# Four part loads of the dt and dt·x rows, and stores by groups of 32 channels, in a two-layer decoder with a Mamba scan

## The chip, the core and the metric

The kernel runs on one core of a Trainium2 chip. The metric is the device time of one execution in microseconds, for a batch of 32 sequences of 256 tokens by 256 features in float32.

## What is computed

For each sequence the reference runs six residual blocks, each followed by a layer normalisation: causal attention, an mLSTM, a gated feed-forward block, a Mamba block, cross attention and a block that attends over the better half of the tokens. Only the Mamba block matters here. Cut to its core, for one sequence of T = 256 steps, with 512 channels and 16 states per channel:

```python
xc = _silu(conv(xi) + conv_b)                       # [T, 512]
dt_lo, Bp, Cp = split(xc @ x_proj_w.T)              # Bp, Cp: [T, 16]
dt = softplus(dt_lo @ dt_proj_w.T + dt_proj_b)      # [T, 512]
A = -exp(A_log)                                     # [512, 16]
def step(h, (dt_t, B_t, C_t, x_t)):
    dA = exp(dt_t[..., None] * A)                   # [512, 16]
    dBx = dt_t[..., None] * B_t[None, :] * x_t[..., None]
    h = dA * h + dBx
    return h, sum(h * C_t[None, :], axis=-1)
y = (scan(step) + Dp * xc) * _silu(z)
out = y @ out_proj_w.T
```

## The kernel before

The batch is worked through one sequence (a row of the batch, called a sequence here) at a time, as a pipeline of phases: in a steady phase the engines work on the first layers of one sequence, the middle of the one before and the last layers of the one before that. One list, `ORDER`, names the steps of a phase; every engine walks through this list and does its share of each step, so each engine's order is fixed by it. Semaphores alone join the engines; there is no barrier between phases.

The Mamba scan is cut into 16 units `mamba_u0` to `mamba_u15`. A unit holds 128 channels (a channel tile `ct`, four of them, unit u has `ct = u // 4`) and four of the 16 states: partition 32·q + d holds state group q of channel d, for q = 0 to 3, and the free axis holds four groups g of 32 channels, 256 steps each. So the channel data dt and dt·x, which the matmuls and activations leave with 128 channels on the partitions (`dtF`, `cvF`), must be laid out again: channel 32·g + d of tile ct goes to partition d, free group g, and that block of 32 partitions stands four times, once for each q. This goes through HBM: the step `mamba_sp` stores `dtF` and `cvF` into the tensors `dt_rows` and `dx_rows`, of shape (1, 4 tiles, 32 d, 4 g, 256), and waits until all eight stores have landed (`rows_stored`). Then `rep(0)` and `rep(1)` load tiles 0 and 1 of both into the buffers `dtR` and `dxR`, two buffers each. The steps `mamba_y0` and `mamba_y1` call `rep(2)` and `rep(3)` once the first and the second tile are scanned. All of it is issued from SP, the sync engine, in its own order.

A unit is: on DVE (VectorE) `mamba_m`, line 1387, dBx = dxR · B, which for the first unit of a tile waits for `dx_loaded`; on ACT (ScalarE) `mamba_u`, line 1065, four activations dA = exp(dtR · A), which for the first unit of a tile wait for `dt_loaded`; on DVE `mamba_u`, line 1394, the scan; on DVE `mamba_c`, line 1400, the product with C; on PE (TensorE) `mamba_s`, line 691, the sum over states.

Around `mamba_sp`, the steps in the list are: `mamba_dt attn0_s3 mamba_sp xattn_x mlstm_c xattn_kv attn0_o0 attn0_t2 xattn_q attn0_t3 attn0_s4 attn0_s5 xattn_s0 xattn_s1 attn0_t4 attn0_s6 attn0_s7 attn0_t5 attn0_o1 mamba_m0 mamba_m1 mamba_u0 attn0_t6 attn0_t7 attn0_o2 mamba_c0 mamba_u1 xattn_t0 xattn_t1 attn0_o3 xattn_s2 xattn_s3 mamba_c1 mamba_s0 mamba_m2 attn0_out mamba_u2`. In these, `attn0_s` is a pair of heads' scores (PE, DVE maximum, ACT exponentials), `attn0_t` their transposes, `attn0_o` the product with the values (PE; an inverse on ACT, line 888; a product on DVE, line 1217), `attn0_out` the output projection (PE line 464; the residual add on DVE, line 1236), `xattn_s` the scores of cross attention (PE lines 721 and 726, DVE line 1442), `xattn_t` their transposes (PE line 736).

B and C rows take a similar way: `mamba_bc` stores them into `bc_rows`, and eight loads (line 1703), each into 32 partitions, bring them back.

Of the kernel before, what the change touches and what calls it, by code (L numbers as in the profile page):

```python
# [4 lines left out]
NB, T, D, P = 32, 256, 256, 128  # L5
# [7 lines left out]
JI = DI // P  # L13
NP = 4
# [4 lines left out]
CUT = 12  # L19
# [138 lines left out]
def build(nc, a, out):  # L158
# [3 lines left out]
    with ctx:  # L162
# [266 lines left out]
        with nc.Block() as block:  # L429
# [427 lines left out]
            def _(act):  # L857
                A = act.activation

                def run(steps, before, k):  # L860
                    sig, was = phases[k], phases[1 - k]
# [37 lines left out]
                    for s in steps:  # L899
# [19 lines left out]
                        elif s.startswith("attn0_s"):  # L919
# [4 lines left out]
                            d = pr[:, p % 2, :]  # L924
# [33 lines left out]
                        elif s.startswith("mlstm_p"):  # L958
                            q = int(s[7:])
# [3 lines left out]
                            d = pr[:, q % 2, :]  # L963
# [37 lines left out]
                        elif s.startswith("ffn0_c"):  # L1001
                            c = int(s[6:])
# [52 lines left out]
                        elif s.startswith("mamba_u"):  # L1055
                            u = int(s[7:])
                            k, ct, ng = nth(steps, u), u // NP, u % NP
                            if ng == 0:
                                act.wait_ge((sig if u < CUT else was)(f"dt_loaded{ct % 2}"), 16 * (ct // 2 + 1))
                            if k >= 2:  # L1060
                                act.wait_ge(sig("scanned"), k - 1)
                            elif made_units(before):
# [27 lines left out]
                        elif s.startswith("xattn_s"):  # L1090
                            u = int(s[7:])
# [9 lines left out]
                        elif s.startswith("xattn_t"):  # L1101
                            u = int(s[7:])
                            g, qt = u // 2, u % 2
# [72 lines left out]
            def _(dve):  # L1176
# [6 lines left out]
                def run(steps, before, k):  # L1183
# [35 lines left out]
                    for s in steps:  # L1219
# [156 lines left out]
                        elif s.startswith("mamba_m"):  # L1376
# [2 lines left out]
                            if u == 0:  # L1379
                                dve.wait_ge(sig("bc_loaded"), 128)  # L1380
                            if ng == 0:
                                dve.wait_ge((sig if u < CUT else was)(f"dx_loaded{ct % 2}"), 16 * (ct // 2 + 1))
                            if k >= 2:
                                dve.wait_ge(sig("y_summed"), k - 1)
                            elif made_units(before):
# [260 lines left out]
            @block.sync  # L1646
            def _(sp):
                def tiles(v):
                    return v.rearrange("b (t p) d -> p (b t) d", p=P)

                def of(v, b):
                    return tiles(v[b:b + 1, :, :] if isinstance(b, int) else v[bass.ds(b, 1), :, :])

                def run(steps, before, k, b, bb):

                    sig, was = phases[k], phases[1 - k]
                    past = Ring(before, was)
                    ring = Ring(steps, sig, past)

                    def rep(ct):  # L1660

                        for v, d, n in ((dtR, dtd, "dt"), (dxR, dxd, "dx")):
                            sp.dma_start(v[ct % 2], d[:, ct, :, :, :].to_broadcast([4, 32, 4, T]))\
                                .then_inc(sig(f"{n}_loaded{ct % 2}"), 16)

                    for s in steps:
                        if s == "turn":
                            if "ffn0_m0" in before:
                                sp.wait_ge(was("x0_ready"), 16)
                            if "moe_ln" in before:  # L1670
                                sp.wait_ge(was("stored"), 16)
                            sp.wait_ge(sig("passed"), 4)
                            sp.sem_clear(was.all)
                            sp.sem_inc(gate(1 - k), 1)
                        elif s == "attn0_x":
                            if "ffn0_ln" in before:
                                sp.wait_ge(was("statsF"), 4)
                            sp.dma_start(cF, of(a["ctx"], b)).then_inc(sig("cF_ready"), 16)
                        elif s == "mlstm_o1":

                            sp.wait_ge(sig("er_ready"), 1)
                            ring.made(sp, "acol")
                            sp.dma_start(wproj, a["wproj"]).then_inc(sig("wproj_ready"), 16)
                        elif s == "mlstm_mean":
                            ring.made(sp, "mO1")
                            sp.dma_start(wcols, a["wcols"]).then_inc(sig("wcols_ready"), 16)
                        elif s == "ffn0_m0":

                            sp.wait_ge(sig("ffn_pool"), 1)
                            sp.wait_ge(sig("ffn_pool"), 2)  # L1690
                            sp.wait_ge(sig("route_act"), 1)
                            ring.taken(sp, "x2T")
                            sp.dma_start(x0[:, :, :], of(a["x"], b + 1)).then_inc(sig("x0_ready"), 16)
                        elif s == "mamba_bc":

                            ring.taken(sp, "xdbl")
                            for i, r in enumerate((B_ROW, C_ROW)):
                                sp.dma_start(scratch[i, :, :, :, :].rearrange("a o b t -> (a o b) t"), xd[r:r + NS, :])\
                                    .then_inc(sig("bc_stored"), 16)
                            sp.wait_ge(sig("bc_stored"), 32)  # L1700
                            for i, v in enumerate((brep, crep)):
                                for q in range(NP):
                                    sp.dma_start(v[32 * q:32 * q + 32, :, :], scratch[i, q, :, :, :]
                                                 .to_broadcast([32, NP, T])).then_inc(sig("bc_loaded"), 16)
                        elif s == "mamba_sp":

                            for v, d, n, c in ((dtF, dtd, "dt", 2), (cvF, dxd, "dx", 3)):
                                sp.wait_ge(sig("mamba_dve"), c)
                                for ct in range(JI):
                                    sp.dma_start(d[0, ct, :, :, :].rearrange("d g t -> g d t"), v[:, ct, :])\  # L1710
                                        .then_inc(sig("rows_stored"), 16)
                            sp.wait_ge(sig("rows_stored"), 2 * JI * 16)
                            rep(0)
                            rep(1)
                        elif s in ("mamba_y0", "mamba_y1"):
                            ct = int(s[7:])
                            sp.wait_ge(sig("scanned"), nth(steps, NP * ct) + NP)
                            rep(ct + 2)
                        elif s == "xattn_c":
                            if "moe_t3" in before:  # L1720
                                past.made(sp, "fT3")
                            sp.dma_start(c4, of(a["ctx"], bb)).then_inc(sig("c4_ready"), 16)
                        elif s == "moe_ln":
                            sp.wait_ge(sig("xB_ready"), 4)
                            sp.dma_start(of(out, bb), x6[:, :, :]).then_inc(sig("stored"), 16)

                for n in W:
                    if n in ROWS:
                        sp.dma_start(W[n][:, :], a[n].to_broadcast([P, ROWS[n]])).then_inc(loaded, 16)
                    elif n != "cemb":  # L1730
                        v = W[n]
                        sp.dma_start(v[:, :] if len(v.shape) == 2 else v[:, :, :], a[n]).then_inc(loaded, 16)
                sp.dma_start(cemb, a["cemb"]).then_inc(loaded, 16)
                sp.dma_start(maski, a["mask"]).then_inc(loaded, 16)
                sp.dma_start(gw, a["gw"]).then_inc(loaded, 16)
                sp.dma_start(wdt, a["wdt"]).then_inc(loaded, 16)
                sp.dma_start(alog, a["alog"]).then_inc(loaded, 16)
                sp.dma_start(x0[:, :, :], of(a["x"], 0)).then_inc(loaded, 16)
                sp.wait_ge(loaded, 16 * NLOAD)
                sp.wait_ge(s_set, 3)  # L1740
                sp.dma_start(selh[1], selh[0]).then_inc(s_set, 16)
                sp.dma_start(sele, selt).then_inc(s_set, 16)
                sp.wait_ge(s_set, 35)

                for p in phases:
                    sp.sem_clear(p.all)
                sp.sem_inc(gate(0), 1)
                sp.sem_inc(go, 1)
                run(part(FIRST), [], 0, 0, None)
                run(part(FIRST, SECOND), part(FIRST), 1, 1, None)  # L1750
                run(ORDER, part(FIRST, SECOND), 0, 2, 0)
                with sp.Fori(3, NB - 1, 2) as b:
                    run(ORDER, ORDER, 1, b, b - 2)
                    run(ORDER, ORDER, 0, b + 1, b - 1)
                run(ORDER, ORDER, 1, NB - 1, NB - 3)
                run(part(SECOND, THIRD), ORDER, 0, None, NB - 2)
                run(part(THIRD), part(SECOND, THIRD), 1, None, NB - 1)
                sp.wait_ge(phases[1]("stored"), 16)
                sp.wait_ge(arrived, 4)
# [63 lines left out]
```

## Time and profile before

| | us |
|---|---|
| median of three runs | 6922.88 (6920.8 to 6933.08) |
| the profiled execution | 6912.12 |
| its span, first to last instruction | 6910.3 |
| PE matmul busy | 5452.8 (79%) |
| DVE busy | 4748.7 (69%) |
| ACT busy | 3862.6 (56%) |
| DMA engines, mean busy share of the queue that the kernel issues to | 13.4% |

No engine is busy throughout: the time is made of chains between engines that each follow one fixed order. So the busy shares say little, and the waits, read at one place of the list at a time, say more. The granted TensorE clock averages 0.832 of full speed.

### The profile page before, as it was taken

The page shows a single profiled execution, that of the slowest core. Times are in us where ns is not written, and L with a number is a line of the kernel's source. Part 1 is how long each engine was busy: PE and PEld are TensorE (multiplying, and loading weights), DVE is VectorE, ACT ScalarE, POOL GpSimd, SP SyncE. Part 2 cuts the span into 40 slices and gives each one's busy share as a digit, 9 for nine tenths or more (in the row PEclk, how much of TensorE's full clock was granted, in tenths as well). Part 3 has the DMA queues.
Part 4 walks back from the last instruction along what each step waited for, and adds up shares of the span by engine and source line. Part 5 has one row for each costly group of instructions (what it writes and reads, how often), then busy time and mean ns, then how long its engine had stood idle before and what let it go on. Part 6 is the DMA issues. An engine that isn't in the chain of part 4 may idle for free. (4 is left out here: it accounts for less than half of the span.)

```text
span 6910.3 us, 106393 instructions
## 1 busy us (share of the span) xinstructions
PE 5452.8 (79%) x40130; PEld 3739.3 (54%) x40130; DVE 4748.7 (69%) x7338; ACT 3862.6 (56%) x9223; POOL 274.1 (4%) x239
## 2 busy tenths in 40 slices
PE   5688877888787788787888878787878887778865
PEld 4455555555555555555555555555555555555543
DVE  2577677677676676676776776776776766776765
ACT  2456555556555565555565555565555655555643
POOL 0000000000000000000000000000000000000000
PEclk8688888888887888878888888888888888888877
DMA  1111111111111111111111111111111111111110
GB/s 60 52 54 36 50 41 46 51 55 38 50 40 47 51 53 35 51 34 51 56 41 45 44 44 51 55 38 50 39 48 51 54 37 51 37 51 51 50 40 11
DMA packets 132111, 318.32 MB, mean 46 GB/s; under 512 B 12576, under 2 KB 80312, under 8 KB 123216
## 3 DMA queue, kind: packets, MB, share of 16 engines
q1 hardware_dynamic: 131536, 310.76, 13.4%
q8 instruction: 347, 5.69, 0.3%
q14 instruction: 228, 1.87, 0.1%
HBM read 267.69 MB, written 42.99 MB: 45 GB/s over the span
## 5 line engine op out<-in xcount | busy, mean ns | idle before, releaser
L1394 DVE TENSOR_TENSOR_SCAN second<-second 128x1024 f32<-128x1024 f32 x512 | 1158.5, 2278 | 145.7 <-ACT second L1065 141.5
L1065 ACT ACTIVATE second<-second,anew 128x255 f32<-128x255 f32 x2048 | 851.4, 502 | 177.7 <-DMA second<-dt_rows 166.7
L1387 DVE TENSOR_TENSOR second<-second 128x1024 f32<-128x1024 f32 x512 | 612.9, 1215 | 438.1 <-DMA second<-dx_rows 317.0
L1098 ACT ACTIVATE third<-bank,xnm 128x256 f32<-128x256 f32 x1024 | 400.9, 475 | 451.9 <-DVE xnm L1442 450.5
L1400 DVE TENSOR_TENSOR second<-second 128x1024 f32<-128x1024 f32 x512 | 614.3, 1215 | 1.3
L691 PE MATMUL ybank<-second,sumi 128*32 128x256 f32 x4096 | 350.7, 429 | 133.9 <-DVE second L1400 103.1
L736 PE MATMUL bank<-ident,third 128*128 128x128 f32 x2048 | 304.0, 300 | 159.9 <-ACT first L935 149.8
L1228 DVE TENSOR_REDUCE nmx<-bank 128x2 f32<-128x512 f32 x256 | 175.9, 687 | 308.4 <-PE bank L499 258.8
L1442 DVE TENSOR_REDUCE xnm<-bank 128x4 f32<-128x1024 f32 x256 | 312.2, 1220 | 95.0 <-PE bank L726 94.1
L736 PEld LDWEIGHTS bank<-ident,third 128*128 128x128 f32 x2048 | 246.3, 153 | 231.5 <-issue 213.8
L927 ACT ACTIVATE first<-bank,nmx 128x256 f32<-128x256 f32 x512 | 247.2, 483 | 171.5 <-DVE nmx L1229 168.8
L726 PE MATMUL bank<-third 32*128 32x256 f32 x2048 | 342.4, 459 | 0.0
L455 PE MATMUL bank<-xT,wq 128*128 128x256 f32 x512 | 182.7, 534 | 144.5 <-ACT xT L882 144.5
L726 PEld LDWEIGHTS bank<-third 32*128 32x128 f32 x2048 | 201.4, 212 | 149.1 <-issue 130.0
L721 PE MATMUL bank<-xmask,identb 128*128 128x512 bf16 x512 | 175.7, 429 | 123.9 <-DVE first L1217 96.1
L691 PEld LDWEIGHTS ybank<-second,sumi 128*32 128x32 f32 x4096 | 97.7, 114 | 293.0 <-DVE second L1400 190.0
L1109 ACT ACTIVATE third<-bank 128x1024 f32<-128x1024 f32 x256 | 249.2, 1009 | 3.8 <-PE bank L736 3.8
L1140 ACT ACTIVATE third<-bank,xnm 128x128 f32<-128x128 f32 x512 | 145.6, 369 | 187.9 <-DVE xnm L1496 177.1
L455 PE MATMUL bank<-xT,first 128*128 128x256 f32 x1024 | 247.3, 403 | 0.0
L1555 POOL TENSOR_TENSOR x<-x,pbr 128x512 f32<-128x512 f32 x32 | 97.8, 3056 | 3751.5 <-DVE x L1207 3751.5
L499 PE MATMUL bank<-first 32*128 32x256 f32 (+1 forms) x2048 | 242.5, 355 | 0.0
L455 PE MATMUL bank<-second,win 128*128 128x256 f32 x1024 | 240.5, 388 | 1.8 <-ACT second L882 1.8
(289 smaller groups left out, 11992.3 us busy)
## 6 DMA issues: line engine op xcount, KB each, us to landing
second<-dt_rows SPq DMA_DIRECT2D x128, 512.0 KB
second<-dx_rows SPq DMA_DIRECT2D x128, 512.0 KB
first<-in_wproj SPq DMA_DIRECT2D x32, 1024.0 KB, 6.1
first<-in_wcols SPq DMA_DIRECT2D x32, 1024.0 KB, 5.0
second<-bc_rows SPq DMA_DIRECT2D x256, 128.0 KB, 3.0
dt_rows<-second SPq DMA_DIRECT2D x128, 128.0 KB
dx_rows<-second SPq DMA_DIRECT2D x128, 128.0 KB
x<-in_x SPq DMA_DIRECT2D x33, 256.0 KB, 2.7
```

Source lines behind the costliest of these rows:

```text
L455: last = mm(bk[:, m * n:(m + 1) * n], w[:, k, (m0 + m) * P:(m0 + m + 1) * P], src[:, k, 0:n], start=(k == 0), stop=(k == kt - 1))
L691: last = mm(ybank[32 * g:32 * g + 32, 0:T], sumi[:, :], hs[k % 2][:, g, :], start=(ng == 0), stop=(ng == NP - 1))
L726: last = mm(bk[:, m * T:(m + 1) * T], xqm[o:o + 32, m, j, qt * P:(qt + 1) * P], xkT[o:o + 32, j, :], start=False, stop=(m == 1), skip_grou ...
L736: last = pe.transpose(bk[:, m * P:(m + 1) * P], xpr[:, u % 2, m * T + k * P:m * T + (k + 1) * P], ident[:, :])
L927: A(d[:, (h + 1) * T:(h + 2) * T], bk[:, 0:T], ACT.Exp, bias=nmx[:, p % 2, h:h + 1])
L1065: last = A(dA[k % 2][:, g, 1:T], dtR[ct % 2][:, g, 1:T], ACT.Exp, scale=anew[:, 4 * ct + g, ng:ng + 1])
L1098: last = A(xpr[:, u % 2, (m0 + m) * T:(m0 + m + 1) * T], bk[:, m * T:(m + 1) * T], ACT.Exp, bias=xnm[:, u % 2, m0 + m:m0 + m + 1])
L1109: A(xpT[:, g % 2, :, :, qt * P:(qt + 1) * P], pair.rearrange("p k (m q) -> p k m q", m=4), ACT.Copy).then_inc(ring.free(f"xTA{u}"), 1)
L1387: TTn(hs[k % 2], dxR[ct % 2], brep[:, ng, :].unsqueeze(1).to_broadcast([P, 4, T]), ALU.mult).then_inc(sig("dBx_ready"), 1)
L1394: dve.tensor_tensor_scan(flat, dA[k % 2].rearrange("p g t -> p (g t)"), flat, 0.0, ALU.mult, ALU.add).then_inc(sig("scanned"), 1)
L1400: TTn(hs[k % 2], hs[k % 2], crep[:, u % NP, :].unsqueeze(1).to_broadcast([P, 4, T]), ALU.mult).then_inc(sig("hc_ready"), 1)
L1442: dve.tensor_reduce(xnm[:, u % 2, :], pair.rearrange("p b (m k) -> p (b m) k", m=2), AX.X, ALU.max, negate=True).then_inc(sig("score_max"), 1)
```

## The change

The bytes that move and the waits that guard them stay the same. What changes is how they are cut into DMAs.

- Loads (`rep`): one DMA for each of dt and dt·x reads the tile's block with a leading dimension that repeats it four times, 4 × 32 × (4·256) on the source side, and writes 128 partitions. In its place stand four DMAs, one for each block of 32 partitions; each reads the block once, 32 × (4·256). 512 KB in one becomes four of 128 KB, and the waits count to 64 for each tile in place of 16.
- Stores (`mamba_sp`): one DMA for each channel tile read 128 partitions with 1 KB of each, and its destination was walked as 4 g × 32 d × 256. In its place stands one DMA for each group g of 32 channels: 32 partitions, 4 KB of each, destination 32 d × 4 ct × 256. There were eight stores of 128 KB and there still are.

```diff
 # ACT, mamba_u: the first unit of a tile
-act.wait_ge((sig if u < CUT else was)(f"dt_loaded{ct % 2}"), 16 * (ct // 2 + 1))
+act.wait_ge((sig if u < CUT else was)(f"dt_loaded{ct % 2}"), 64 * (ct // 2 + 1))
 # DVE, mamba_m: the first unit of a tile
-dve.wait_ge((sig if u < CUT else was)(f"dx_loaded{ct % 2}"), 16 * (ct // 2 + 1))
+dve.wait_ge((sig if u < CUT else was)(f"dx_loaded{ct % 2}"), 64 * (ct // 2 + 1))
 # SP, rep(ct)
 for v, d, n in ((dtR, dtd, "dt"), (dxR, dxd, "dx")):
-    sp.dma_start(v[ct % 2], d[:, ct, :, :, :].to_broadcast([4, 32, 4, T]))\
-        .then_inc(sig(f"{n}_loaded{ct % 2}"), 16)
+    for q in range(NP):
+        sp.dma_start(v[ct % 2][32 * q:32 * q + 32, :, :], d[0, ct, :, :, :])\
+            .then_inc(sig(f"{n}_loaded{ct % 2}"), 16)
 # SP, mamba_sp
 for v, d, n, c in ((dtF, dtd, "dt", 2), (cvF, dxd, "dx", 3)):
     sp.wait_ge(sig("mamba_dve"), c)
-    for ct in range(JI):
-        sp.dma_start(d[0, ct, :, :, :].rearrange("d g t -> g d t"), v[:, ct, :])\
-            .then_inc(sig("rows_stored"), 16)
-sp.wait_ge(sig("rows_stored"), 2 * JI * 16)
+    for g in range(4):
+        sp.dma_start(d[0, :, :, g, :].rearrange("c d t -> d c t"),
+                     v[32 * g:32 * g + 32, :, :]).then_inc(sig("rows_stored"), 16)
+sp.wait_ge(sig("rows_stored"), 8 * 16)
 rep(0)
 rep(1)
```

On SP, at `mamba_sp` of one phase, the program before has this order (line, what is written and read, the shape as the instruction carries it, how many in a row):

```order
L1703 DMA second<-bc_rows 32x1024 x8
L1710 DMA dt_rows<-second 4x32x256 x4
L1710 DMA dx_rows<-second 4x32x256 x4
L1663 DMA second<-dt_rows 128x1x1024
L1663 DMA second<-dx_rows 128x1x1024
L1663 DMA second<-dt_rows 128x1x1024
L1663 DMA second<-dx_rows 128x1x1024
```

The changed program has this one at the same place:

```order
L1704 DMA second<-bc_rows 32x1024 x8
L1711 DMA dt_rows<-second 32x4x256 x4
L1711 DMA dx_rows<-second 32x4x256 x4
L1664 DMA second<-dt_rows 32x1024 x4
L1664 DMA second<-dx_rows 32x1024 x4
L1664 DMA second<-dt_rows 32x1024 x4
L1664 DMA second<-dx_rows 32x1024 x4
```

The stores keep their number and take another shape; behind them four loads become 16. Nothing moves on PE, DVE, ACT or GpSimd; on SP `rep(2)` and `rep(3)` grow from two DMAs to eight in the same way.

## Rows read from the trace of the kernel before

**Rows 1.** The first line of the profile page.

```profile
span 6910.3 us, 106393 instructions
```

**Rows 2.** Longest waits, whole span: who waited, for what; us, times, longest.

```profile
DVE second L1387 <- DMA second<-dx_rows: 317.0, 32, 20.9
...
ACT second L1065 <- DMA second<-dt_rows: 166.7, 32, 14.2
...
DVE xnm L1442 <- PE bank L726: 94.1, 131, 6.0
...
DVE first L1236 <- PE bank L464: 77.5, 32, 4.0
```

**Rows 3.** Timeline of SP, two sequences: start, us, line, what is issued, count.

```profile
3112.14 4.38 SPq L1703 DMA_DIRECT2D second<-bc_rows  x8
3119.41 2.32 SPq L1710 DMA_DIRECT2D dt_rows<-second  x4
3121.78 4.63 SPq L1710 DMA_DIRECT2D dx_rows<-second  x4
3133.38 0.53 SPq L1663 DMA_DIRECT2D second<-dt_rows  x1
3133.95 0.52 SPq L1663 DMA_DIRECT2D second<-dx_rows  x1
...
3325.80 2.31 SPq L1710 DMA_DIRECT2D dt_rows<-second  x4
```

**Rows 4.** Timeline of DVE behind these stores; in brackets idle time before, and releaser.

```profile
3136.84 0.42 DVE L1217 TENSOR_TENSOR first<-bank,first 128x256 f32<-128x256 f32 x1 [2.91 <-ACT first L888]
3147.37 2.36 DVE L1387 TENSOR_TENSOR second<-second 128x1024 f32<-128x1024 f32 x2 [10.11 <-DMA second<-dx_rows]
...
3158.56 1.22 DVE L1442 TENSOR_REDUCE xnm<-bank 128x4 f32<-128x1024 f32 x1 [1.53 <-PE bank L726]
...
3164.52 0.69 DVE L1236 TENSOR_TENSOR first<-bank,x 128x512 f32<-128x512 f32 x1 [2.47 <-PE bank L464]
```

**Rows 5.** Timeline of ACT, same stretch.

```profile
3136.32 0.42 ACT L888 ACTIVATE first<-first 128x256 f32<-128x256 f32 x1
3142.22 1.70 ACT L1065 ACTIVATE second<-second,anew 128x255 f32<-128x255 f32 x4 [5.48 <-DMA second<-dt_rows]
```

**Rows 6.** Timeline of PE: two stretches, the second behind these stores.

```profile
3102.82 3.62 PE L464 MATMUL bank<-wout,second 128*128 128x256 f32 x16
...
3137.80 1.09 PE L736 MATMUL bank<-ident,third 128*128 128x128 f32 x8
3144.76 1.94 PE L736 MATMUL bank<-ident,third 128*128 128x128 f32 x8 [5.86 <-ACT first L935]
...
3159.33 5.16 PE L464 MATMUL bank<-wo,first 128*128 128x256 f32 x16
```

**Rows 7.** Stretches: length, busy us (count) by engine, granted clock, DMA share, GB/s.

```profile
3113.00:3118.00 5.00, 5.00 (x36) 4.16 (x36) 1.02 (x2) 4.66 (x10) 0.00 (x0) 1.00 0.73 209
3120.00:3133.00 13.00, 12.03 (x86) 7.96 (x84) 8.29 (x17) 10.05 (x26) 0.00 (x0) 1.00 0.26 82
...
3140.00:3142.00 2.00, 0.00 (x0) 0.00 (x0) 0.00 (x0) 0.00 (x0) 0.00 (x0) 0.95 0.25 100
...
3154.00:3156.00 2.00, 2.00 (x10) 0.73 (x6) 2.00 (x3) 0.00 (x0) 0.00 (x0) 0.50 0.24 98
```

**Rows 8.** DMA issues, whole span: count, KB of one, median us from issue to landing.

```profile
second<-bc_rows SPq DMA_DIRECT2D x256, 128.0 KB, 3.0
...
out<-yB SPq DMA_DIRECT2D x32, 256.0 KB, 2.2
```

**Rows 9.** The last sequence: timelines of SP and DVE.

```profile
6665.71 2.34 SPq L1710 DMA_DIRECT2D dt_rows<-second  x4
...
6672.10 1.23 DVE L1442 TENSOR_REDUCE xnm<-bank 128x4 f32<-128x1024 f32 x1 [0.38 <-PE bank L726]
6694.24 2.36 DVE L1387 TENSOR_TENSOR second<-second 128x1024 f32<-128x1024 f32 x2 [20.91 <-DMA second<-dx_rows]
```

## The prediction

> **What bounds the kernel now.** I read the list of waits over the whole span first, then the timelines of SP, DVE, ACT and PE around the place that it names, then the stretches of that place with the DMA share and the clock. The reader is to see one thing in the first view: of all waits of an engine that computes for a transfer, two stand out, and both come 32 times, once for each sequence. DVE waits 317.0 us for the rows of dt·x, ACT 166.7 us for those of dt [rows 2]. The two overlap, so they aren't added.
>
> In one sequence it goes like this. SP issues the eight stores from 3119.41 on; it gets to the first load at 3133.38, 13.97 us later, since it waits until all stores have landed [rows 3]. DVE has done its work ahead of `mamba_m0` at 3136.84 + 0.42 = 3137.26 and then stands for 10.11 us, until 3147.37, 13.99 us after the first load was issued [rows 4]. ACT stands from 3136.74 to 3142.22 [rows 5]. PE does its last transposes at 3137.80 to 3138.9 and then stands until 3144.76 [rows 6]. From 3140 to 3142 no engine that computes does anything [rows 7]. So this wait isn't hidden by other work: it lies on the path that sets the end, in each sequence, whose period is 3325.80 − 3119.41 = 206.4 us [rows 3].
>
> Why do the transfers take so long? While the stores run, the DMA engines' busy share is 0.26, at 82 GB/s; while the loads run it is 0.25, at 100 GB/s [rows 7]. A share of a quarter, steady with work queued, reads as four of 16 engines at work. Close by in the same sequence, the eight loads of B and C rows, 128 KB each into 32 partitions, run at a share of 0.73 and 209 GB/s [rows 7], and SP issues the eight in 4.38 us, 0.55 us apiece [rows 3]: they are limited by how fast SP issues them, not by the engines.
>
> **The change part by part.** The new loads have the form of those B and C loads, 32 × 1024 elements from HBM into 32 partitions, so their price is known from rows of that form. The new stores have the same outer size of 32 on both sides. No row shows a store out of 32 partitions, so it is bounded from both sides below.
>
> The issue: two DMAs of the old loads were issued 3133.95 − 3133.38 = 0.57 us apart [rows 3]. I take 0.57 us for each DMA of the changed kernel.
>
> The stores: eight issues as before, 8 × 0.57 = 4.6 us. From the last issue to landing I take 2.2 us, the store of 256 KB [rows 8]. So the loads could start 6.8 us after the first store in place of 13.97. The other bound is that the stores gain nothing: 13.97 us. I take 6.8, because the shape that the stores now have is nearer to the loads of rows 3 that ran at 209 GB/s than to the old 4 × 32 × 256 one.
>
> The loads: the first tile's dt needs four issues, 2.3 us, and its dt·x four more, so the last part is issued after 8 × 0.57 = 4.6 us and lands 3.0 us later [rows 8]: 7.6 us in place of 13.99. If the parts went at the old 100 GB/s, it would again be some 14 us.
>
> Together: dt·x is there 6.8 + 7.6 = 14.4 us after the first store, at 3133.8 of the shown sequence, and dt 2.3 us before. DVE asks for it at 3137.26, ACT at 3136.74 for dt. Both find it there, with 3.4 us to spare for DVE. The cover is the attention work of the list between `mamba_sp` and `mamba_m0`; if the stores gained nothing, the cover would be too short, and 14.0 + 7.6 = 21.6 us against 17.85 (3137.26 − 3119.41) would leave a wait of 3.7 us in each sequence.
>
> The last sequence has no attention of a next one for cover. There DVE is ready at 6672.10 + 1.23 = 6673.33, only 7.6 us after the first store [rows 9]. 14.4 − 7.6 = 6.8 us of its 20.91 us stay. So of 317.0 us the change takes 317.0 − 6.8 = **310 us**.
>
> What is late next? ACT loses its lead: now it restarts 5.15 us ahead of DVE (3142.22 against 3147.37), then 0.5 us. That is still enough: DVE does two products, 2.36 us [rows 4], ahead of the scan, and ACT's four activations take 1.70 us [rows 5]. Further down both go through the same steps, and ACT's are the shorter ones up to `xattn_s2`.
>
> The clock is a second term. PE's granted clock is 1.00 ahead of the stall; after PE has stood, it falls to 0.50, the lower of its two levels (1.2 and 2.4 GHz), and is still there at 3154 to 3156 [rows 7]. Eight transposes then take 1.94 us in place of 1.09, and the 16 matmuls of line 464, 5.16 us in place of 3.62 at another place with the high level [rows 6]. DVE pays for it right behind the stall: it waits 1.53 us for scores and 2.47 us for the output projection [rows 4]; the latter comes to 77.5 us in 32 waits [rows 2]. Without the stall, PE waits only until ACT has copied the next transposes, some tenths of a us, and should stay at the high level. Then the projection's 3.62 us lie beside two maxima, a product and another product on DVE, about 1.2 us each (the maximum is in rows 4), 4.7 us in sum: covered. I count the 77.5 us. The waits for scores (94.1 us in all, at eight places of a sequence, two of them here) I leave out of the sum: of these two places some 1 us a sequence, 32 us, is the most to get.
>
> The edits of one answer: 24 more DMAs a sequence on SP, 13.7 us of issue. `rep(1)` follows `rep(0)` and is not asked for until unit 4, long after; `rep(2)` and `rep(3)` have no wait in the list at all (32 waits, all of them at unit 0). Behind them on SP stands the end of the phase, which SP reaches as late as now, since its two load groups end at 6.8 + 16 × 0.57 = 15.9 us after the first store, against 16.3 (13.97 + 4 × 0.57) today. Cost nothing; if that cover were gone, 3.4 us a sequence (six more issues ahead of the first dt·x) is the price. The counts of 64 cost nothing.
>
> Sum: 310 + 77.5 = 388 us, of a span of 6910.3 us [rows 1]: 6522. The profiled execution took 1.8 us more than its span and lay 10.8 us under the median of the runs shown. Taken off that median: 6922.9 − 388 = **6535 us**. Between the 310 alone (6613) and 388 + 32 (6503) lies the forecast.
>
> A rule of the Trainium skill says why a quarter of the engines works today: the page "DMA: Bandwidth & Descriptors", section "Why a DMA increments its semaphore by 16 and not by 1", has a DMA spread over the largest number of engines up to 16 that divides the outermost sizes of both sides. That is 4 for 4 and 128, and 16 for 32 and 32; with the share of 0.25 the trace agrees for the old form, and no run here shows the new stores. By that rule the sum stays the 6535.
>
> **The rivals.** *The stores stay where they are*, so the change does only half of what it says: 32 partitions of SBUF may not feed 16 engines, and no row shows it. Then each sequence gains only the loads' 13.99 − 7.6 = 6.4 us, 32 × 6.4 = 205 us, and PE still stands long enough for the lower clock: 6718 us. For it speaks that no store of this form is in the trace; against it the share of loads into 32 partitions.
>
> *A new wait takes part of the place.* With ACT's lead gone, a chain of PE, ACT and DVE behind `mamba_u1` may become late, and the clock may fall all the same. I price it as the term of the clock with its sign turned: 310 − 77.5 = 233 us, 6690 us. For it speaks that many waits of 1 to 3 us lie between these engines; against it that PE has no long gap left there.
>
> *Slower.* The parts share whatever path limits them, stores and loads take as long as now, and the first dt·x has six more issues ahead of it: 6 × 0.57 = 3.4 us more wait in each sequence, 32 × 3.4 = 109 us, 7032 us. It turns the sign once the last part lands later than 13.99 us after the first load, or all of it later than 27.96 us (3119.41 to 3147.37) after the first store; I expect 14.4. Against it speaks a share of 0.25 beside one of 0.73 [rows 7]. The same page, in "Rules for kernel authors", advises against cutting a transfer into partition halves, as they serialize on the same engines; that holds for transfers that use all engines, and the trace shows that this one does not.
>
> *No difference*: some other chain ends the sequence and the wait is only passed on. Against it stands that all engines rest from 3140 to 3142 [rows 7]. 6923 us.
>
> **How the numbers follow.** The forecast, 6503 to 6613, has 0.62; a new wait (6690) 0.14; the stores unchanged (6718) 0.12; more than the forecast, by waits for scores elsewhere, 0.04; no difference 0.04; slower 0.04. A range of 6480 to 6690 holds the first two and the fourth, about 8 in 10. A measurement of this kernel can tell about 0.2% from no change. Faster by more than that: 0.62 + 0.14 + 0.12 + 0.04 = 0.92; same 0.04; slower 0.04.
>
> **What would show it.** The wait of DVE for dt·x falls from 317 us to about 7, ACT's for dt to under 5. From the first store to the first load some 7 us; a DMA share near 0.7 while stores and loads run. The clock stays at 1.00 through `attn0_out`, and the wait at line 1236 is gone. The period falls from 206.4 to about 194 us. Wrong would be: a share that stays near 0.25, a first load 14 us after the first store, or a wait of several us at `mamba_u1`, `attn0_o3` or `xattn_s2` that isn't there now.

## The result and the profile after

| | before | after |
|---|---|---|
| median, us | 6922.72 (6920.8 to 6933.08) | 6440.84 (6437.18 to 6442.66) |
| span of the profiled execution | 6910.3 | 6438.3 |
| mean granted clock | 0.832 | 0.865 |

The ratio is 0.930, with a 95% interval of 0.9284 to 0.9317: 482 us faster by the medians, 472 by the spans. The forecast was 6535 with a range of 6480 to 6690. The sign was right, the gain was 388 us by forecast and 482 by measurement, and the time lies below the range.

The first lines of the page of the changed kernel: DVE's busy share has risen from 69% to 74%, with next to the same busy time.

```profile
span 6438.3 us, 107161 instructions
...
PE 5224.7 (81%) x40130; PEld 3626.6 (56%) x40130; DVE 4739.5 (74%) x7338; ACT 3852.6 (60%) x9223; POOL 274.1 (4%) x239
```

The waits over the whole span, those that answer to [rows 2], and two from further down the list that matter below (the lines above 1663 kept their numbers; bank is a bank of PSUM that PE fills):

```profile
DVE sm L1307 <- PE bank L640: 160.0, 32, 8.8
...
DVE xnm L1442 <- PE bank L726: 52.4, 78, 6.2
...
DVE yB L1450 <- PE bank L464: 33.3, 31, 2.1
...
DVE first L1236 <- PE bank L464: 7.0, 2, 3.8
DVE second L1387 <- DMA second<-dx_rows: 6.2, 1, 6.2
...
ACT second L1065 <- DMA second<-dt_rows: 2.2, 1, 2.2
```

The wait for dt·x has shrunk from 32 times to once, in the last sequence. In the kernel before the first and the third of these rows read:

```profile
DVE sm L1307 <- PE bank L640: 191.6, 32, 8.8
...
DVE yB L1450 <- PE bank L464: 45.0, 31, 2.1
```

SP's timeline of one steady sequence, beside [rows 3]: four stores take 1.77 us to issue, four loads 1.71 to 1.81, so 0.45 us each; from the first store to the first load it is 2919.47 − 2913.76 = 5.71 us, where it was 13.97. The next sequence begins 191.3 us later, where it was 206.4.

```profile
2913.76 1.77 SPq L1711 DMA_DIRECT2D dt_rows<-second  x4
2915.57 1.92 SPq L1711 DMA_DIRECT2D dx_rows<-second  x4
2919.47 1.71 SPq L1664 DMA_DIRECT2D second<-dt_rows  x4
2921.22 1.81 SPq L1664 DMA_DIRECT2D second<-dx_rows  x4
...
3105.09 1.75 SPq L1711 DMA_DIRECT2D dt_rows<-second  x4
```

DVE's timeline at the place of [rows 4]: line 1387 follows line 1217 with no idle time, and neither the maxima of line 1442 nor the residual add of line 1236 has any before it.

```profile
2931.18 0.42 DVE L1217 TENSOR_TENSOR first<-bank,first 128x256 f32<-128x256 f32 x1 [2.91 <-ACT first L888]
2931.52 2.35 DVE L1387 TENSOR_TENSOR second<-second 128x1024 f32<-128x1024 f32 x2
...
2939.95 2.35 DVE L1442 TENSOR_REDUCE xnm<-bank 128x4 f32<-128x1024 f32 x2
...
2944.48 0.68 DVE L1236 TENSOR_TENSOR first<-bank,x 128x512 f32<-128x512 f32 x1
```

PE at the place of [rows 6]: 0.28 us of idle time in place of 5.86, and the projection takes 3.72 us in place of 5.16.

```profile
2933.52 1.06 PE L736 MATMUL bank<-ident,third 128*128 128x128 f32 x8 [0.28 <-ACT first L935]
...
2940.28 3.72 PE L464 MATMUL bank<-wo,first 128*128 128x256 f32 x16
```

Stretches of this sequence while the stores and while the loads run, beside [rows 7]: the share of the DMA engines is 0.80 and 0.89, at 209 and 211 GB/s. Each of these stretches holds the whole transfer with its start and its end, 1 MB in 5 us and 2 MB in 10 us, so these rates are means; in the middle the loads go faster, as the last section shows.

```profile
2914.00:2919.00 5.00, 5.00 (x36) 3.90 (x36) 3.71 (x10) 3.28 (x7) 0.00 (x0) 1.00 0.80 209
2920.00:2930.00 10.00, 9.03 (x89) 5.91 (x90) 5.11 (x8) 8.89 (x25) 0.00 (x0) 1.00 0.89 211
```

The DMA issues of the changed kernel show what the old ones didn't, the time to landing: 3.0 and 3.5 us for a part, 2.4 us for a store.

```profile
second<-dt_rows SPq DMA_DIRECT2D x512, 128.0 KB, 3.0
second<-dx_rows SPq DMA_DIRECT2D x512, 128.0 KB, 3.5
...
dt_rows<-second SPq DMA_DIRECT2D x128, 128.0 KB, 2.4
```

So the theory after the result: the wait is gone as forecast, and the rest, 472 − 311 = 161 us, might be the low clock behind it, priced too low. The rivals to test: that stores or loads alone made the difference; that cutting a load in more DMAs is what helps, not the number of engines; that what came on top has another cause than the clock.

### The profile page after: what moved, and what is told of

Read it like the earlier page. It is cut to its first block and busy times, and to the rows that moved or that the text cites. A ratio compares the mean times of both kernels' runs of the same rounds, so it can differ in the third digit from the quotient of the medians.

```text
span 6438.3 us, 107161 instructions
## 1 busy us (share of the span) xinstructions
PE 5224.7 (81%) x40130; PEld 3626.6 (56%) x40130; DVE 4739.5 (74%) x7338; ACT 3852.6 (60%) x9223; POOL 274.1 (4%) x239
## 5 line engine op out<-in xcount | busy, mean ns | idle before, releaser
L1394 DVE TENSOR_TENSOR_SCAN second<-second 128x1024 f32<-128x1024 f32 x512 | 1158.6, 2278 | 147.5 <-ACT second L1065 144.1
L1387 DVE TENSOR_TENSOR second<-second 128x1024 f32<-128x1024 f32 x512 | 614.1, 1215 | 142.5 <-PE ybank L691 96.7
L455 PE MATMUL bank<-xT,wq 128*128 128x256 f32 x512 | 201.7, 578 | 142.3 <-ACT xT L882 142.3
L736 PE MATMUL bank<-ident,third 128*128 128x128 f32 x2048 | 278.7, 283 | 18.2 <-ACT first L935 8.0
L726 PE MATMUL bank<-third 32*128 32x256 f32 x2048 | 292.8, 403 | 0.0
L736 PEld LDWEIGHTS bank<-ident,third 128*128 128x128 f32 x2048 | 225.8, 143 | 90.0 <-issue 72.3
L691 PEld LDWEIGHTS ybank<-second,sumi 128*32 128x32 f32 x4096 | 97.2, 113 | 290.9 <-DVE second L1400 190.9
L455 PEld LDWEIGHTS bank<-xT,wq 128*128 128x128 f32 x512 | 153.7, 308 | 187.3 <-ACT xT L882 152.2
L726 PEld LDWEIGHTS bank<-third 32*128 32x128 f32 x2048 | 176.3, 185 | 123.0 <-issue 110.2
L882 ACT ACTIVATE third<-bank 128x256 f32<-128x256 f32 (+1 forms) x192 | 86.1, 449 | 254.3 <-PE bank L769 159.4
## 6 DMA issues: line engine op xcount, KB each, us to landing
x<-in_x SPq DMA_DIRECT2D x33, 256.0 KB, 2.8
```

Source lines behind the costliest of these rows:

```text
L455: last = mm(bk[:, m * n:(m + 1) * n], w[:, k, (m0 + m) * P:(m0 + m + 1) * P], src[:, k, 0:n], start=(k == 0), stop=(k == kt - 1))
L691: last = mm(ybank[32 * g:32 * g + 32, 0:T], sumi[:, :], hs[k % 2][:, g, :], start=(ng == 0), stop=(ng == NP - 1))
L726: last = mm(bk[:, m * T:(m + 1) * T], xqm[o:o + 32, m, j, qt * P:(qt + 1) * P], xkT[o:o + 32, j, :], start=False, stop=(m == 1), skip_grou ...
L736: last = pe.transpose(bk[:, m * P:(m + 1) * P], xpr[:, u % 2, m * T + k * P:m * T + (k + 1) * P], ident[:, :])
L1387: TTn(hs[k % 2], dxR[ct % 2], brep[:, ng, :].unsqueeze(1).to_broadcast([P, 4, T]), ALU.mult).then_inc(sig("dBx_ready"), 1)
L1394: dve.tensor_tensor_scan(flat, dA[k % 2].rearrange("p g t -> p (g t)"), flat, 0.0, ALU.mult, ALU.add).then_inc(sig("scanned"), 1)
```

## The experiments

**Loads alone.** The changed kernel with the stores of before.

```diff
-for g in range(4):
-    sp.dma_start(d[0, :, :, g, :].rearrange("c d t -> d c t"), v[32 * g:32 * g + 32, :, :])
+for ct in range(JI):
+    sp.dma_start(d[0, ct, :, :, :].rearrange("d g t -> g d t"), v[:, ct, :])
```

> The loads are cut in four as in the change, the stores stay as before (4 x 32 x 256). Theory (stores and loads each were held to a quarter of the DMA engines, and a low TensorE clock behind the stall cost more): first load about 14 us after the first store as before, dt·x there 7 us later, at 21 us, against the 17.85 us at which VectorE asks; some 3 us of wait a sequence stay, about 110 us in 32. With part of the clock term back: 6590 to 6700 us. Rival (the stores alone held the chain): above 6850.

Measured: 6616.05 us against 6907.32 in the same comparison, ratio 0.9572 (0.9545 to 0.96).

**Stores alone.** The kernel before with the stores of the change.

> The stores go by groups of 32 channels as in the change, the loads stay one DMA of 128 partitions each. Theory: first load 5.7 us after the first store (14 before), dt·x 14 us later, at 19.7 us against 17.85; some 2 us of wait a sequence stay, about 65 us in all, ScalarE doesn't wait and TensorE's gap is short, so most of the clock term is back: 6520 to 6620 us. Rival (the loads alone held the chain): above 6850.

Measured: 6604.65 us, ratio 0.9545 (0.9516 to 0.9574). Both times lie in the ranges: either part alone is worth about 300 us, the rival of each falls. The sum of the two would be more than the whole, since either alone already takes 225 to 230 us of the 317 of the wait. But the wait for dt·x, 92.2 and 87.0 us, isn't all that is missing to the changed kernel, which is 164 to 175 us faster still. The waits of DVE in the two kernels, loads alone first:

```profile
DVE second L1387 <- DMA second<-dx_rows: 92.2, 32, 12.9
...
DVE first L1236 <- PE bank L464: 69.8, 26, 4.5
```

```profile
DVE second L1387 <- DMA second<-dx_rows: 87.0, 31, 14.2
...
DVE first L1236 <- PE bank L464: 76.5, 26, 4.5
```

The wait at the projection stays almost whole. "Most of the clock term is back", as I had written of the stores, was wrong. The timeline of PE in that kernel, and the clock, show it for one sequence: DVE waits 2.76 us for dt·x, PE then stands 3.38 us for DVE's line 1217, the clock, at 1.00 before, is at 0.50 afterwards, and the projection takes 5.47 us.

```profile
3013.41 2.36 DVE L1387 TENSOR_TENSOR second<-second 128x1024 f32<-128x1024 f32 x2 [2.76 <-DMA second<-dx_rows]
...
3018.44 0.89 PE L721 MATMUL bank<-xmask,identb 128*128 128x512 bf16 x2 [3.38 <-DVE first L1217]
...
3025.25 5.47 PE L464 MATMUL bank<-wo,first 128*128 128x256 f32 x16
```

```profile
3014.00:3016.00 2.00, 1.06 (x28) 0.61 (x20) 2.00 (x3) 2.00 (x5) 0.00 (x0) 1.00 0.29 113
...
3020.00:3022.00 2.00, 2.00 (x10) 0.66 (x6) 2.00 (x3) 0.00 (x0) 0.00 (x0) 0.50 0.24 98
```

**The clock alone.** The kernel before, wait and all, with matmuls on PE that nobody reads, ahead of the transposes for which PE stands.

```diff
 for n, k in (("xTA", 0), ("xTB", 1)):
+    if u == 0 and k == 1:
+        for _ in range(24):
+            mm(ybank[:, T:2 * T], ident[:, :], W["wo0"][:, 0, :], start=True, stop=True)
     bk = ring.open(pe, f"{n}{u}")
```

> The kernel before, with 24 matmuls of 128 x 128 by 256 columns more on TensorE at the place where it stands during the stall, into PSUM columns that nobody reads; the wait for dt·x stays. Theory (behind the stall the low clock costs 3 to 5 us a sequence of its own): the wait stays at about 317 us, the clock stays at its high level, VectorE's waits for scores and for the output projection right behind shrink as in the changed kernel (77.5 to under 20 us at the projection): 6770 to 6840 us. Rival (the clock costs nothing, the gain beyond the wait comes from elsewhere): 6915 us or more.

Measured: 6786.21 us against 6907.32, ratio 0.982 (0.9803 to 0.9837): 121 us faster, with 1536 more matmul instructions. The wait for dt·x is still there, 316.4 us; that of the projection is nearly gone, 14.5 of 77.5 us, that for scores fell from 94.1 to 66.0 and that at the gate of the feed-forward block, far behind the stall, from 191.6 to 167.1. These three make 115.6 us. The waits (its lines are those of before plus 4 on DVE and 1 on PE), and the clock while DVE and ACT stand:

```profile
DVE second L1391 <- DMA second<-dx_rows: 316.4, 32, 20.4
...
DVE sm L1311 <- PE bank L641: 167.1, 32, 9.8
...
DVE xnm L1446 <- PE bank L727: 66.0, 93, 15.7
...
DVE first L1240 <- PE bank L465: 14.5, 11, 3.8
```

```profile
3086.00:3088.00 2.00, 2.00 (x11) 1.77 (x10) 0.00 (x0) 0.00 (x0) 0.00 (x0) 1.00 0.25 94
```

So the clock has a price of its own, 121 us, which the transfers have no part in. This run settles 121 of the 161 us beyond the wait; for the other 40 no run shows the cause.

**Two engines.** The changed kernel, but each load in two DMAs of 64 partitions with a leading dimension of 2 on the source side; the waits count to 32 for each tile.

```diff
-for q in range(NP):
-    sp.dma_start(v[ct % 2][32 * q:32 * q + 32, :, :], d[0, ct, :, :, :])
+for q in range(2):
+    sp.dma_start(v[ct % 2][64 * q:64 * q + 64, :, :], d[:, ct, :, :, :].to_broadcast([2, 32, 4, T]))
```

> Stores as in the changed kernel, each load cut in two DMAs of 64 partitions, whose source repeats the block with a leading dimension of 2. Theory (the outermost size sets how many DMA engines take part): the loads run on two engines, at half of the speed before, share about 0.13 and 50 GB/s; dt·x is there 5.7 + 24 = some 30 us after the first store, later than the 28 us of the kernel before, although the stores are fast: 6930 to 7050 us. Rival (cutting a load in more DMAs is what makes it faster): between the stores alone and the changed kernel, 6440 to 6560 us.

Measured: 7002.53 us, ratio 1.0131 (1.0114 to 1.0148): slower than before, although the stores are the fast ones and each load is cut in two. The stretch of the loads has a DMA share of 0.12, at 45 GB/s, and the wait for dt·x has grown from 317 to 410.4 us.

```profile
2942.00:2990.00 48.00, 35.05 (x264) 21.77 (x263) 24.61 (x29) 25.50 (x60) 0.00 (x0) 0.75 0.12 45
```

```profile
DVE second L1387 <- DMA second<-dx_rows: 410.4, 32, 22.4
```

The shares are 0.12, 0.25 and 0.89 for an outermost size of 2, 4 and 32 on the source side, so cutting as such is ruled out. By the rule of the Trainium skill on how many engines a DMA is spread over ("DMA: Bandwidth & Descriptors", "Why a DMA increments its semaphore by 16 and not by 1") these are 2, 4 and 16 of 16 engines. The traces agree.

**Matmuls in the other gaps.** If the low clock costs time wherever PE has stood, the changed kernel has more to give. At places where PE stands late in a sequence it gets matmuls into the bank that it opens next anyway; the place of the wait moves behind them.

```diff
+def warm(name):
+    bk = ring.open(pe, name)
+    for _ in range(WARM.get(name, 0)):
+        mm(bk[:, 0:T], ident[:, :], W["wo0"][:, 0, :], start=True, stop=True)
+    return bk
 ...
-pe.wait_ge(sig("gate_dve"), 4)
-bk = ring.open(pe, "grow")
+bk = warm("grow")
+pe.wait_ge(sig("gate_dve"), 4)
```

> The changed kernel, with 5, 5, 12 and 7 matmuls of 128 x 128 by 256 columns more on TensorE at four places late in a sequence where it stands (ahead of the transposes of the mLSTM's output, of x2, of the gate row, and of the token pick), into the bank that it opens next anyway. Theory (TensorE's low clock after it has stood costs time at every place where VectorE waits for it soon after): the clock stays high there, VectorE's waits for TensorE at the gate of the feed-forward block (4.9 us a sequence) and at the two outputs shrink by 2 to 3 us a sequence: 6340 to 6400 us. Rival (only the stall for dt and dt·x mattered, or these matmuls come in the way themselves): 6430 us or more.

> As the one before, with 5 and 4 such matmuls more at two places ahead of the mLSTM's products (ahead of the transpose of its gate column and of its normaliser). Theory: VectorE's wait of 3.1 us a sequence for the mLSTM's products shrinks too, 1 to 2 us more: 6280 to 6370 us. Rival: no faster than the one before.

> As the last, with about half as many matmuls at each of the six places. Theory: TensorE still stands for part of each gap, the clock falls in some of them: between the changed kernel and the one with all, 6340 to 6430 us. If the matmuls themselves come in the way where they are many, this one is the fastest of the three.

Measured, against 6919.79 us in one comparison: 6327.91 (ratio 0.9141, 0.9126 to 0.9157), 6299.45 (0.911, 0.9091 to 0.9129) and 6326.19 (0.9138, 0.9122 to 0.9153). The first is faster than its range, the second lies in its range, and the third, with half of the matmuls, is just below the range and as fast as the first. All three beat the changed kernel, whose ratio is 0.930. No run moves the waits behind the opening of the banks without adding the matmuls, so the clock's part in these gains isn't shown apart from that. The mean clock rises from 0.865 to 0.906, 0.931 and 0.907. Where it shows, in the first of the three (lines + 8 on DVE, + 8 or 9 on PE): the wait at the output of cross attention falls from 33.3 to 2.1 us and that at the feed-forward gate from 160.0 to 143.1; a wait for ACT at the scan, 144.1 us in the changed kernel, falls to 109.0 with the chain ahead of it. The second was faster by another way than expected: the wait that it aimed at, for the mLSTM's products (line 1275 before), fell only from 101.5 to 97.2 us against the first, while the one for the sums at line 1387 fell from 89.3 to 56.7.

```profile
DVE sm L1315 <- PE bank L648: 143.1, 32, 9.2
...
DVE second L1402 <- ACT second L1073: 109.0, 47, 2.9
...
DVE yB L1458 <- PE bank L473: 2.1, 1, 2.1
```

**The short gap.** The kernel with the stores alone, with seven such matmuls in the gap of 3.38 us, ahead of the opening of the banks of `xattn_s2`.

> The kernel with the new stores and the old loads (VectorE waits some 2.7 us for dt·x, and TensorE stands 3.4 us behind it), with 7 matmuls of 128 x 128 by 256 columns more on TensorE in that gap. Theory (there the low clock, set off by the short gap, keeps VectorE's 70 to 80 us of waits for the output projection): these waits nearly vanish and those for scores shrink: 6460 to 6530 us, while the wait for dt·x stays at about 87 us. Rival (what is missing to the changed kernel is the wait for dt·x alone and what it delays): 6580 us or more.

Measured: 6557.19 us against 6908.98, ratio 0.9486 (0.947 to 0.9502), where the stores alone had 0.9545. This missed the range on the slow side and lies below the rival's time. The waits at the projection fell as expected, from 76.5 to 21.0 us, those for scores only from 84.0 to 78.7; and the wait for dt·x did not stay, it fell from 87.0 to 49.7.

```profile
DVE xnm L1446 <- PE bank L730: 78.7, 126, 8.4
DVE second L1391 <- DMA second<-dx_rows: 49.7, 25, 12.7
...
DVE first L1240 <- PE bank L465: 21.0, 24, 4.1
```

So the short gap explains most of the missing wait at the projection, but not all that the stores alone lack to the changed kernel. Why the wait for dt·x fell with it was not followed up.

**The order of the parts.** The changed kernel with the parts issued as 0, 2, 1, 3; told under the last heading.

## Why the prediction was right, and where it was wrong

*What bounds the kernel* was right. The two waits lay on the path: DVE's wait for dt·x fell by 310.8 us, ACT's for dt from 166.7 to 2.2.

*A quarter of the engines* was right, and the two-engine run shows it from the other side. That the loads of B and C rows are limited by SP's issue and not by the engines was wrong for the new loads, whose share is 0.89.

*The terms of the chain* were near. Issue: 0.45 us against 0.57 taken. First store to first load: 5.71 us against 6.8. First load to the landing of dt·x: 1.75 + 1.81 us of issue and 3.5 us to landing, 7.1 against 7.6. The wait that stays, in the last sequence alone: 6.2 us against 6.8. Sum: 311 us against 310.

*What is late next*: nothing new in this stretch, as forecast; ACT's lost lead costs next to nothing there (DVE's waits for ACT at the scan, line 1394: 141.5 us before, 144.1 after).

*The clock* is the step that failed: by its size, and in part by its path. I counted 77.5 us, the waits at the projection right behind the stall; they fell by 70.5. I left the waits for scores out and held 32 us for the most that they could give; they fell by 41.7 us. And I looked no further than the projection. But waits of DVE for PE fell elsewhere too: 31.6 us at the gate of the feed-forward block (line 1307), about a hundred us later in the sequence, 12.2 at the scores of the first attention (line 1228), 11.7 at the output of cross attention (line 1450); line 1217's for ACT fell by 10.9, DVE's busy time by 9.2. The rest of the list gave some 27 us back, the largest piece 15.0 at line 1387, which waits more for the sums on PE (81.7 to 96.7). Together 472 us. Pieces of some 10 us aren't firm: the run with another order of the parts, as fast as the changed kernel, has 256.0 at line 1228, next to the 258.8 of before. So the term was mis-sized: 161 us remain beyond the wait where I had counted 77.5. The run with the matmuls in the stall shows 121 as the clock's own; the rest stays open.

I also misread the path to the low clock. I wrote that the clock falls after PE has stood and "is still there at 3154 to 3156". In the sequence shown it had come back to 1.00 at 3150 to 3152 and fell again after PE had stood a second time, 3.31 us, for DVE's line 1217, which dt·x had made late (in others, as at 1470 to 1478, it stayed at 0.50 in between):

```profile
3150.00:3152.00 2.00, 0.00 (x0) 0.00 (x0) 2.00 (x2) 0.15 (x1) 0.00 (x0) 1.00 0.25 100
3152.00:3154.00 2.00, 1.61 (x6) 0.71 (x8) 2.00 (x3) 0.00 (x0) 0.00 (x0) 0.51 0.26 104
```

```profile
3152.39 1.01 PE L721 MATMUL bank<-xmask,identb 128*128 128x512 bf16 x2 [3.31 <-DVE first L1217]
```

Over the span PE waited 96.1 us at this second place before and 15.0 after. With the stores alone it waited 86.0 there, though its first wait had shrunk to some tenths of a us, and the wait at the projection stayed. With the matmuls in the stall, which in that trace keep PE busy until 3095.5 while DVE restarts at 3093.78, it waited 12.4 there, and the projection's wait fell to 14.5. With the stores alone and matmuls in the second gap it fell to 21.0. So to close the first gap isn't enough: for the projection the second has to close.

At line 1307 it is the clock as well, at least in part: before, the 32 matmuls of the feed-forward columns take 8.76 us, after the change 7.15, since the clock has risen by their start (at 3244 to 3246 before it is 0.50, at 3022 to 3024 after 1.00). The kernel with the matmuls in the stall has 7.15 too, with the wait for dt·x still there (third line).

```profile
3244.33 8.76 PE L455 MATMUL bank<-xT,first 128*128 128x256 f32 x32
```

```profile
3022.71 7.15 PE L455 MATMUL bank<-xT,first 128*128 128x256 f32 x32
```

```profile
3185.66 7.15 PE L456 MATMUL bank<-xT,first 128*128 128x256 f32 x32
```

Why it rises sooner there, with PE's gaps ahead of that place next to the same, stays open.

*The range* left the low side short: I gave "more than the forecast" 0.04, and its bound was a list of waits at two places. *The rival on the stores* fell: they ran at a share of 0.80. *A new wait* fell. *Slower* fell for this change. The run with two engines was slower, but by another mechanism than that rival's: the loads had fewer engines, although the stores were fast. *The cost of 24 more DMAs on SP*: nothing behind them was late.

## What to carry to other kernels

Look at the DMA engines' busy share while a transfer runs that somebody waits for: here a steady 0.25 with work queued was the mark of an outermost dimension that let only four of the engines take part, a repeat of 4 in front of the loads and an outer 4 that a rearrangement had left in the stores. When a stall goes, price the clock for the whole sequence and not for the next wait: here it was a quarter of the gain by the run that shows it alone, 121 of 482 us, and at most a third. Matmuls that nobody reads, put where TensorE stands, bought 121 us without touching the stall and some 140 us beyond the change. Two parts that each shorten a chain don't add: either alone gave some 300 of 482 us, since either alone already took most of the wait. And a short rest of the wait can keep nearly the whole of the clock's price at the next place: 69.8 and 76.5 of 77.5 us at the projection.

## What the runs showed of the hardware that I had not expected

Spread over all engines, the loads went 2.1 times as fast as before (211 against 100 GB/s, a mean over ten us; 2.3 times in the middle, with a median of 231 from 2 to 8 us behind the first load, over 30 sequences), not four times: I had put the rate of such parts down to SP's issue, but the share of 0.89 says that the engines were busy. In the kernel before, one load of 1 MB into 128 partitions ran at 389 GB/s with a share of 0.94:

```profile
3207.00:3209.00 2.00, 2.00 (x25) 1.08 (x28) 0.00 (x0) 0.60 (x1) 0.00 (x0) 0.50 0.94 389
```

That load differs in size too, 1 MB against 128 KB, so it isn't shown which of the two, the 32 partitions or the small parts, is what costs. One run changed the order alone, `for q in (0, 2, 1, 3)`.

> The changed kernel with the four parts of a load issued in the order 0, 2, 1, 3 (partitions 0 to 31, 64 to 95, 32 to 63, 96 to 127). Theory (parts of 32 partitions reach only half of the ways into SBUF, those of 0 to 63 one half and those of 64 to 127 the other, so that neighbours in the old order hold each other up): the 2 MB of loads behind the stores go at 250 to 290 GB/s in place of 211, and no slower than SP issues them; no time to gain, since no wait for them is left but in the last sequence: 6430 to 6445 us. Rival (the rate is that of the descriptors, whatever their order): 211 GB/s again.

Measured: 6438.02 us against 6908.98, ratio 0.9313 (0.9297 to 0.9329), no other time than the changed kernel, as expected. The loads went at 251 GB/s, at a share of 0.98; the stretch runs from just behind the first issue to the last.

```profile
3116.50:3123.00 6.50, 5.53 (x42) 3.27 (x40) 3.87 (x6) 5.65 (x16) 0.00 (x0) 1.00 0.98 251
```

The same stretch of the changed kernel, from 0.76 us behind the first issue:

```profile
2920.23:2926.73 6.50, 5.53 (x42) 3.27 (x40) 3.86 (x6) 5.64 (x16) 0.00 (x0) 1.00 0.94 235
```

From 2 to 8 us behind the first load the medians of 30 sequences are 250 and 231 GB/s, so the expected rate was met at its lower edge; the 211 that it set against it is the mean over ten us, which is 211 in both kernels. The Trainium skill ("SBUF — State Buffer", "Door 1: The DMA port swizzle (why [64,N] ≈ [32,N])") has 32 partitions reach half of the ports by which DMAs enter SBUF, and partitions 64 on the other half. Order matters in the direction of that rule, 250 against 231 at the same bytes and DMAs; that it falls short of 389 is not explained by it alone, and what else holds the parts wasn't tried.

With the stores alone, a wait of DVE of 2.76 us for dt·x was followed by a gap of PE of 3.38 us, and in that sequence the granted clock went from 1.00 at 3014 to 3016 to 0.50 at 3020 to 3022: a rest of the wait much shorter than the 10 us of before still ended in the low clock.
